# Two graph-attention and expert layers on eight cores: a reordered opening and close, and 35 matrix products that nobody reads

## What was changed

Opening: group 2 and group 3 get their reciprocal deviations one after the other instead of in one step; group 3 is centred on VectorE, no longer on GpSimd; the four groups are turned into banks 4, 5, 2 and 3 instead of 4, 5, 4 and 5; the low halves of groups 2 and 3 are made ahead of the first tile's maxima, not between them; the first value products come behind all score chunks; the copy of the turned bias comes one norm later; 6, 4 and 3 products of 384 columns that nothing reads are put between TensorE's steps.
Close: VectorE copies the last group's mixed output, not ScalarE, and it is turned ahead of the front part's turns; ScalarE does both front exponentials in a row; the last key term comes before turn 5; the front maxima move to earlier places; 18 and 4 unread products stand around the last norm's turn.

```diff
+        def keep_clock_pe(pe, b, times):
+            for _ in range(times):
+                pe.matmul(bank[b][0:TALL, 0:GROUP * TALL], gate_terms[:, 0, :], gate_terms[:, :, :],
+                          start=True, stop=True)
...
-        RSTD_STEPS = (0, 1, 2, 4)
+        RSTD_STEPS = (0, 1, 2, 3, 4)
+        TURN_BANK = (4, 5, 2, 3)
...
         def first_centre_dve(dve, g):
             dve.wait_ge(post.rstd_done, g + 1)
+            if g >= 2:
+                dve.wait_ge(post.turned, g - 1)
...
             mm.then_inc(w_turned, 1)
+            pe.wait_ge(terms_made, 1)
+            keep_clock_pe(pe, 0, 6)
             pe.wait_ge(qkv_b_loaded, 48)
...
             for c in range(CHUNKS):
-                if c == 2:
-                    v_pe(pe, 0)
                 pe.wait_ge(t_lo, 1)
                 pe.wait_ge(post.lo_done, c + 1)
                 chunk_pe(pe, A, 0, c)
+            v_pe(pe, 0)
             v_pe(pe, 1)
...
-            masked_max0(dve, A, 0, 0, {1: 2, 2: 3})
+            masked_max0(dve, A, 0, 0)
...
-        SCORES_AT_LAST = {2: 0, 3: 1, 6: 2}
+        SCORES_AT = {(2, 1): 0, (LAST, 2): 1, (LAST, 6): 2}
...
-        def last_copy_act(act, h):
-            held(act, (mixed_in, EXPERTS * GROUPS), (moe_turned, LAST))
+        def last_copy_dve(dve, h):
+            held(dve, (mixed_in, EXPERTS * GROUPS), (moe_turned, LAST))
             mine = slice(h * HALF_W, (h + 1) * HALF_W)
-            act.activation(oT[:, mine], bank[OUT_OF_GROUP[LAST]][:, mine], ACT.Copy).then_inc(moe_copied, 1)
+            dve.tensor_copy(oT[:, mine], bank[OUT_OF_GROUP[LAST]][:, mine]).then_inc(copied_dve, 1)
...
+        def hold_clock_pe(pe, b, times):
+            for _ in range(times):
+                pe.matmul(bank[b][:, 0:GROUP * TALL], ident16[:, :], gate_terms[:, :, :], start=True, stop=True)
...
# gpsimd
-            first_centre_gp(gp, LAST_GROUP)
...
# scalar
             first_hi_act(act, 0)
+            first_centre_act(act, 2)
             first_hi_act(act, 1)
-            first_centre_act(act, 2)
...
-            own_exp_act(act, 0, 0)
-            for h in range(2):
-                last_copy_act(act, h)
-            for c in (0, 1):
-                own_spill(act, "act", c)
-            own_exp_act(act, 0, 1)
-            for c in (2, 3, 4):
+            for u in range(OWN):
+                own_exp_act(act, 0, u)
+            for c in (0, 1, 2, 3, 4):
                 own_spill(act, "act", c)
...
# tensor
             first_turn_pe(pe, 0)
+            keep_clock_pe(pe, 0, 4)
             first_turn_pe(pe, 1)
             t_pe(pe, 0)
             first_turn_pe(pe, 2)
             first_turn_pe(pe, 3)
+            keep_clock_pe(pe, 0, 3)
...
-            for c in (0, 1):
-                own_turn_pe(pe, c)
             for h in range(2):
                 last_turn_pe(pe, h)
-            own_turn_pe(pe, 2)
+            for c in (0, 1, 2):
+                own_turn_pe(pe, c)
...
             own_values_pe(pe, 0, 0, FRONT[2:3])
+            last_b_pe(pe)
             own_turn_pe(pe, 5)
-            last_b_pe(pe)
...
+            pe.wait_ge(terms_made, 6)
+            hold_clock_pe(pe, TURN_BANKS[0], 18)
             norm_turn(pe, pre, I1, PRE_BANK, (own["normed"], OWN), tiles=OWN)
+            hold_clock_pe(pe, TURN_BANKS[0], 4)
...
# vector
             first_stats_dve(dve, 2)
+            fold_bias_dve(dve)
             first_stats_dve(dve, 3)
             first_centre_dve(dve, 1)
             split_dve(dve, early_splits[:1], 0)
             first_lo_dve(dve, 0)
+            first_centre_dve(dve, 3)
             first_lo_dve(dve, 1)
             mask_dve(dve, at[0], 0, 0)
             t_dve(dve, 0)
+            first_lo_dve(dve, 2)
+            first_lo_dve(dve, 3)
...
+            for h in range(2):
+                last_copy_dve(dve, h)
```

More of the change, by code:

```diff
@@ L247, in two_layer_graph_moe @@
         ONE = D - 1
-        LAST_GROUP = GROUPS - 1
         first_neg, first_shift = sem("first_neg"), sem("first_shift")
-        centred_dve, centred_gp = sem("centred_dve"), sem("centred_gp")
+        centred_dve = sem("centred_dve")
         t_ready, t_hi, t_lo = sem("t_ready"), sem("t_hi"), sem("t_lo")
@@ L306, in first_centre_dve @@
                                   first["rstd"][:, n:n + 1], ALU.subtract, ALU.mult).then_inc(centred_dve, 1)
[L309 to L313, removed]
         def first_turn_pe(pe, g):
             for eng_centred, n in ((post.centred, GROUP), (centred_dve, GROUP), (post.centred, 2 * GROUP),
-                                   (centred_gp, GROUP))[g:g + 1]:
+                                   (centred_dve, 2 * GROUP))[g:g + 1]:
                 pe.wait_ge(eng_centred, n)
-            if g >= 2:
-                pe.wait_ge(post.lo_done, g - 1)
             for u in range(GROUP):
-                mm = pe.transpose(bank[4 + g % 2][:, u * P:(u + 1) * P], first_xn[g % 2][:, u, :], ident[:, :])
+                mm = pe.transpose(bank[TURN_BANK[g]][:, u * P:(u + 1) * P], first_xn[g % 2][:, u, :], ident[:, :])
             mm.then_inc(post.turned, 1)
@@ L328, in first_hi_act @@
             act.wait_ge(post.turned, g + 1)
-            act.activation(xT[:, g, 0, :], bank[4 + g % 2][:, :], ACT.Copy).then_inc(post.hi_done, 1)
+            act.activation(xT[:, g, 0, :], bank[TURN_BANK[g]][:, :], ACT.Copy).then_inc(post.hi_done, 1)
         def first_lo_dve(dve, g):
             dve.wait_ge(post.hi_done, g + 1)
-            dve.tensor_tensor(xT[:, g, 1, :], bank[4 + g % 2][:, :], xT[:, g, 0, :], ALU.subtract)\
+            dve.tensor_tensor(xT[:, g, 1, :], bank[TURN_BANK[g]][:, :], xT[:, g, 0, :], ALU.subtract)\
                .then_inc(post.lo_done, 1)
@@ L355, in fold_dve, with fold_bias_dve @@
                                   bank[W_BANK][:, w * D + ONE:(w + 1) * D], None, ALU.subtract).then_inc(w_folded, 1)
+        def fold_bias_dve(dve):
             dve.wait_ge(bias_turned, 1)
@@ L484, in scores_pe, with masked_max0 @@
                 chunk_pe(pe, A, n, c)
-        def masked_max0(dve, A, g, u, norm_before={}):
+        def masked_max0(dve, A, g, u):
             n, w = GROUP * g + u, u % 2
@@ L492, in masked_max0 @@
             for c in range(CHUNKS):
-                if c in norm_before:
-                    first_lo_dve(dve, norm_before[c])
                 held(dve, (A.s["scores_ready"], CHUNKS * n + c + 1),
@@ L1251, in experts_dve @@
                     post_dve(dve, g - 1, e, post_at(g))
-                if g == LAST and e in SCORES_AT_LAST:
-                    own_scores_dve(dve, SCORES_AT_LAST[e])
-                    if SCORES_AT_LAST[e] == FRONT[-1]:
+                if (g, e) in SCORES_AT:
+                    own_scores_dve(dve, SCORES_AT[g, e])
+                    if SCORES_AT[g, e] == FRONT[-1]:
                         own_max_dve(dve, 0)
@@ L1366, in two_layer_graph_moe @@
         LAST_BANKS, LAST_XN_BANK = (4, 7), 7
+        copied_dve = sem("copied_dve")
         LAST_POST = GROUPS + LAST
@@ L1372, in last_tile @@
             return x[:, GROUP * LAST + u, :]
-        def last_copy_act(act, h):
-            held(act, (mixed_in, EXPERTS * GROUPS), (moe_turned, LAST))
+        def last_copy_dve(dve, h):
+            held(dve, (mixed_in, EXPERTS * GROUPS), (moe_turned, LAST))
             mine = slice(h * HALF_W, (h + 1) * HALF_W)
-            act.activation(oT[:, mine], bank[OUT_OF_GROUP[LAST]][:, mine], ACT.Copy).then_inc(moe_copied, 1)
+            dve.tensor_copy(oT[:, mine], bank[OUT_OF_GROUP[LAST]][:, mine]).then_inc(copied_dve, 1)
         def last_turn_pe(pe, h):
-            held(pe, (moe_copied, LAST + 1 + h), (weighed, EXPERTS * GROUPS), (at[0].s["normed"], TILES))
+            held(pe, (copied_dve, h + 1), (weighed, EXPERTS * GROUPS), (at[0].s["normed"], TILES))
             for t in range(2):
@@ L1449, in last_norm_turn_pe @@
                 if u == 0:
-                    held(pe, (centred_dve, GROUP + 2))
+                    held(pe, (centred_dve, 2 * GROUP + 2))
                 if u == 2:
```

## What the kernel has to compute

```python
x = x + elu(attention(layernorm(x)))          # q, k, v of 128; scores where adj > 0; softmax over 2048 keys
x = x + moe(layernorm(x))                     # x_n + sum of top 2 of 8 experts, gelu, 128 -> 128 -> 128
x = x + elu(gat(layernorm(x)))                # Wh = h @ W; e = leaky(Wh @ a1 + (Wh @ a2).T); masked softmax; @ Wh
x = x + ffn(layernorm(x))                     # sum of top 2 of 8 experts, relu, 128 -> 256 -> 128
```

## Where the time went without the edit

| | before |
|---|---|
| device time, median of 3 | 265.58 us |
| profiled execution | 265.42 us, span of its slowest core 263.5 us |
| TensorE busy | 231.8 us (88%) |
| VectorE busy | 195.3 us (74%) |
| ScalarE busy | 154.8 us (59%) |
| GpSimd busy | 124.5 us (47%) |
| granted TensorE clock, cores | 0.985 to 0.993 |

### One profiled run, no edit

One profiled execution on the slowest core, in us unless ns is written; L12 is line 12 of the kernel. 1 busy time (PEld: TensorE's weight loads), 2 busy tenths in 40 slices (PEclk: granted clock), 3 DMA queues, 4 the chain that ended last, 5 costly groups with the idle time before them and its releaser, 6 DMA issues. The chain is left out here.

```text
span 263.5 us, 4794 instructions; the slowest of 8 cores (261.7 to 263.5 us)
## 1 busy us (share of the span) xinstructions
PE 231.8 (88%) x1544; PEld 158.0 (60%) x1544; DVE 195.3 (74%) x614; ACT 154.8 (59%) x267; POOL 124.5 (47%) x168
## 2 busy tenths in 40 slices
PE   1689889999999998999989979779989978993995
PEld 0545547777777766777767534334545433982795
DVE  1949999888989999998867268886576575666533
ACT  1354776667676785757677755626536437761341
POOL 2799999766566898562011501681480060301100
PEclk9999999999999999999999999999999999999599
DMA  6984777474445414940000000000000000000000
GB/s 166 253 249 160 223 208 189 131 238 162 160 159 159 162 40 154 288 160 1 2 0 2 1 0 0 2 0 0 1 4 0 1 0 2 1 2 0 0 2 20
DMA packets 6798, 21.78 MB, mean 83 GB/s; under 512 B 1491, under 2 KB 4214, under 8 KB 4470
## 3 DMA queue, kind: packets, MB, share of 16 engines
q1 hardware_dynamic: 6624, 21.28, 26.4%
q10 hardware_dynamic: 150, 0.20, 0.4%
HBM read 21.35 MB, written 0.13 MB: 81 GB/s over the span
## 5 line engine op out<-in xcount | busy, mean ns | idle before, releaser
L449 POOL TENSOR_SCALAR mask_slot<-slotA 128x256 bf16<-128x256 int32 x56 | 65.3, 1166 | 22.2 <-DVE mx L497 19.1
L538 ACT ACTIVATE pT<-bank 128x512 f16<-128x512 f32 x64 | 38.0, 598 | 30.2 <-PE bank L520 30.0
L560 PE MATMUL bank<-pT,v 128*128 128x256 f16 x384 | 51.4, 273 | 0.0
L533 DVE TENSOR_TENSOR pT<-bank,pT 128x512 f16<-128x512 f32 x64 | 42.9, 685 | 9.0 <-ACT pT L538 8.1
L474 PE MATMUL bank<-xT,tT 128*128 128x512 f16 x192 | 45.7, 387 | 0.0
L520 PE MATMUL bank<-ident,z 128*128 128x128 f32 x256 | 38.4, 274 | 4.5 <-DVE pT L533 3.6
L560 PEld LDWEIGHTS bank<-pT,v 128*128 128x128 f16 x384 | 37.5, 98 | 3.8
L520 PEld LDWEIGHTS bank<-ident,z 128*128 128x128 f32 x256 | 29.7, 141 | 10.4 <-issue 5.6
L497 DVE CUSTOM_DVE_ANT_0 z<-bank,mask_slot 128x512 f32<-128x512 f32 x56 | 35.2, 683 | 0.6
L831 PE MATMUL bank<-hid_ring,w2a 128*128 128x512 f32 x64 | 33.4, 602 | 1.6 <-DVE hid_ring L820 1.4
L509 ACT ACTIVATE z<-z,neg_max 128x2048 f32<-128x2048 f32 x16 | 31.9, 1996 | 1.8 <-DVE neg_max L501 1.8
(11 more groups left out here) (217 smaller groups left out, 370.2 us busy)
## 6 DMA issues: line engine op xcount, KB each, us to landing
slotA<-in_adj SPq DMA_DIRECT2D x16, 1024.0 KB, 6.3
x<-in_x SPq DMA_DIRECT2D x4, 256.0 KB, 5.6
w1b_raw<-in_w1b SPq DMA_DIRECT2D x1, 1024.0 KB, 10.5
w2b<-in_w2b SPq DMA_DIRECT2D x1, 1024.0 KB, 13.8
raw<-in_w1a SPq DMA_DIRECT2D x1, 512.0 KB, 8.2
w2a<-in_w2a SPq DMA_DIRECT2D x1, 512.0 KB, 7.3
raw<-in_wqkv ACTq DMA_DIRECT2D x1, 192.0 KB, 4.7
out<-x SPq DMA_DIRECT2D x1, 128.0 KB, 1.9
```

Source lines behind the costliest of these rows:

```text
L449: return eng.tensor_scalar(mask_of(n)[:, cols], adj_slot[:, n % ADJ_RING, cols], 0.0, MASKED, ALU.is_le, ALU.mult)
L533: eng.tensor_tensor(pT16[:, u // 2, keys, 1, rows], src, pT16[:, u // 2, keys, 0, rows], ALU.subtract).then_inc(A.s[f"spilled{q % 2}"], 1)
L538: eng.activation(pT16[:, u // 2, keys, 0, rows], src, ACT.Copy).then_inc(A.s["spilled_hi"], 1)
L560: mm = pe.matmul(bank[6 + w][:, 0:PAIR * P], v16[:, j, s, :], pT16[:, w, j, t, :], start=j == 0 and n == 0, stop=j == TILES - 1 and n == 2)
```

## Timing with the edit

Change in run time: -1.2%.

The changed kernel takes 262.31 us (median of 4 runs, 262.19 to 262.41), the kernel before 265.64 us beside it: ratio 0.9878, 95% interval 0.9861 to 0.9895, so 3.3 us faster. The profiled execution took 262.39 us; the spans of its eight cores are 259.5 to 260.6 us, before 261.7 to 263.5.

What follows compares the result with a forecast made beforehand. Most of the span was taken as attention and first experts, TensorE over nine tenths busy, so an earlier start reaches the end. Opening 1.5, front part 0.1 and clock 2.5 us off 265.6 gave 261.5 us, range 260.2 to 263.2.

Steps and rivals of the forecast that it cites:

- The clock in the close: Around the last norm's turn: unread products keep the clock up; hidden products save 1.7 us, mix 0.65, turn and gates 0.2: 2.5 us.
- The opening: Kernel start: low halves moved into VectorE's wait and full-rate scores bring the first row's maximum 1.8 us earlier; 1.5 us carried.
- The 13 unread products of the opening: Opening, before the scores: unread products should bring TensorE's full rate, where the first six score products took 2.77 us.
- The front part of the close: Close before the last norm: earlier last addition and about 0.7 us TensorE idling for ScalarE's spills about cancel: 0, perhaps 0.3 us won.
- the earlier addition: Close, front part: copying on VectorE brings the last addition, at 225.88 us after 3.54 us of waiting, some 1.5 us forward.
- the strongest loss: Close: if the clock falls anyway, 18 products end 1.7 us past the tiles' arrival, opening's gain lost: 267.3 us; slower 0.03.

## Looking back

### Why the prediction was right, and where it was not

The forecast was 261.5 us with a range of 260.2 to 263.2; 262.31 us lies in it. The time fell by 3.3 us where 4.1 were forecast. The main cause of the gain is the granted clock in the close: without the 22 products that nobody reads there, and all else changed, the kernel takes 264.78 us, so they bring 2.5 of the 3.3 us. In the mean of the eight cores the close behind the last norm's turn brings 1.9 us and the opening 1.8 us, and the experts and the front part of the close give 0.7 and 0.3 us back: 2.7 us. The device time fell by more than the mean, since the fall of the clock had cost the slowest core more. That the total came so near has luck in it: the opening's term was met for another reason than the one given, and a loss of 0.7 us stood in no term.

**The clock in the close: forecast 2.5 us, right in mechanism, and in size by the device time.** Before, TensorE rested 4.0 us ahead of the last norm's turn, the granted clock fell to 0.50 (1.2 GHz), and the 18 products of the experts' hidden layer behind it took 4.00 us on the slowest core. The 18 unread products fill 3.1 us of that rest, the clock stays at 1.00, and the hidden products take 2.13 us. In the mean of the eight cores, turn to end went from 20.1 to 18.2 us, which is less than forecast; on the slowest core it went from 20.8 to 18.3. The clock had fallen at 241.0 to 243.2 us, earlier on some cores than on others, and had cost them between 1.0 and 2.7 us; with the products all eight take 18.3 to 18.5 us. The Trainium skill (TensorE: Matmul & The Clock Gate, Part 1) has it that a gate grants the clock at 1.2 or 2.4 GHz by how busy TensorE has been recently. By that, the trace agrees: 0.50 behind the empty rest of 4.0 us, 1.00 with the rest filled.

**The opening: forecast 1.5 us carried, measured 1.8; the size near by luck, the reason wrong.** The step that failed was that VectorE's two low halves between the maxima, and the half rate of the first score products, set the first row of scores, and that this is what attention inherits. The first row's exponential did come earlier, by 2.5 us in the mean (23.66 to 21.12 us), where 1.8 us were forecast for its maximum. But the maximum over the third score chunk of the next tile then waited 0.81 us for GpSimd's mask, and what is left there, 1.77 us, is what arrives at attention's end, 1.79 us. With the centring of group 3 back on GpSimd, and all the rest of the new opening kept, that chunk starts at 25.88 us, as it did before the change (25.95), though the first row's exponential was still 1.0 us earlier (22.66 us). GpSimd's eighth piece of the mask ends just ahead of it each time: at 25.59 us before, 24.04 us after, 25.73 us with the centring put back. So the 2.2 us that GpSimd was freed of are what the rest of the opening needs in order to count. That run took 266.30 us, 2.3 us more than the lost start of 1.7 us explains: TensorE's rest grew from 1.62 to 2.83 us there, and the clock fell behind it, between 27.6 and 30.0 us, on seven of eight cores.

**The 13 unread products of the opening: forecast to bring the full rate, shown to be needless for it.** Without them all four score chunks still ran at full rate, 2.76 us for twelve products, on all eight cores, and attention ended at 144.76 us against 144.89. Before the change the first six took 2.2 to 2.8 us. The rise to full rate came between 19.1 and 21.3 us before the change, between 13.3 and 16.4 us without these products and between 12.9 and 16.1 us with them. What made it come earlier, if not the products, was not isolated. TensorE's shorter rests are a candidate: ahead of group 2's turn 1.1 us before and none in that run, ahead of group 1's 0.6 to 1.5 us before and 0.3 to 0.4. The rest at group 2 alone is not enough, for on two of the eight cores the rise came ahead of that turn.

**The front part of the close: forecast 0 to 0.3 us won, measured 0.3 lost.** The last addition came forward (its wait fell from 3.54 to 0.20 us), and TensorE paused 0.55 us for ScalarE's spills behind both exponentials (0.7 forecast). Two steps failed. TensorE was said to have had no pause there; it had one of 1.01 us, for the first exponential, and in its place the new order has 0.52 us for the copies and the 0.55 us. And the earlier addition was priced as a gain; but TensorE's products follow one another there almost without a wait in either order, up to the last ones, and the earlier addition frees nothing on them. With the old order put back, the stretch from the last mix to the own rows' last value product is 15.55 us instead of 15.87. Since the pauses add up to nearly the same, where the 0.3 us arise in the new order stays open.

**The moved front maxima: not in the sum, and 0.7 us lost.** This is the term that was left out, and it makes up most of the miss. The prediction priced both ends and took the middle as unchanged, though the diff moved 1.3 us of VectorE's work into group 2. There the second maximum ran beside GpSimd's addition of the skip and took 1.75 us instead of 0.68; the weighing behind it came late, and TensorE waited 1.30 us for it. The last group got 0.9 us back. Put back to their old places, the maxima cost 0.66 us less at the last mix; put where GpSimd is idle, 1.52 us less, and the kernel takes 261.43 us. The Trainium skill (SBUF — State Buffer, SBUF: two separate sides) says that a VectorE operation with two SBUF inputs and a GpSimd operation that reads SBUF take one pair of ports in turn, and that the later one is blocked until the other has ended. The trace fits to 0.13 us: the stretched maximum began 0.38 us after the addition and ended 0.55 us after it, and where GpSimd is idle such a maximum takes 0.68 us in all.

The forecast of the strongest loss, the unread products running on at half rate past the tiles' arrival, did not come: the 18 took 3.09 us and ended 1.09 us ahead of the turn.

Open is how often the clock falls in group 2. The wait of 1.30 us there was followed by a fall on 7 of 40 profiled cores, those of the five programs with the maxima early in group 2; on the 24 cores of the three programs with them elsewhere, which have no such wait, there was no fall. It cost about 1 us of the device time when the slowest core was hit.

### What to carry to other kernels

Where TensorE rests some microseconds ahead of a stage that it bounds, look at the granted clock of that stage; products that nobody reads can hold it, if they end before the real ones are ready. Price every moved instruction by what the other engines do at its new place, VectorE against GpSimd above all, and put it where both its engine waits and GpSimd is idle. When an opening gets faster, ask which wait comes last one tile later: that one sets what is carried on.

### What the runs showed of the hardware that was not expected

- A VectorE maximum over two SBUF operands of 128x512 took 1.75 us beside a GpSimd addition of 128x512, and 0.68 us with GpSimd idle; the addition took 1.58 us instead of 1.27. In the last group GpSimd's centring of four tiles took 2.69 us beside such maxima, 1.74 us without.
- Short rests of TensorE in otherwise dense work were followed by a fall of the granted clock on some cores and not on others of one program: a rest of 2.8 us early in attention on seven of eight cores, one of 2.0 us there on the only core that had it, one of 1.3 us in the experts on 7 of 40. A rest of 1.6 us early in attention was followed by none on 47 cores.
- In the opening the windows of the profile show a granted clock of 1.00 on the slowest core before and after the change, while six score products took 2.77 us before and twelve took 2.76 us after. The trace's clock entries begin only with the rise, at 21.00 us on that core before the change, where its products go from half to full rate; ahead of the first entry the durations alone tell the rate.
